# Linear attention schedule: scores one quad behind the features, and a bound with constants

## The edit

The scores of a quad (steps 1 and 2) move from one round behind its features to three, its product with v from three rounds behind to five. The values of a sequence (`DPRE` step 2), the drains (`DDR`) and the output product (`DFIN`) move two rounds later to match, and stage E begins 20 rounds behind D in place of 18. E's bound on the maxima reads two constants in place of one constant and a tile of constants, which is no longer made.

```diff
     for b in range(B):
         d = 4 + PAIRS * b
-        e = d + 18
+        e = d + 20
         items.append((d - 4, 5, "XT", (b,), 1))
-        items.append((d - 2, 5, "DPRE", (b,), (0, 0, 2)))
-        items += [(d - 1 + 2 * i, (3, 2, 4, 3), "QUAD", (b, i), (0, 1, 1, 3)) for i in range(QUADS)]
-        items += [(d + 5 + 4 * c, 5, "DDR", (b, c), 1) for c in range(KC)]
-        items.append((d + 10, 5, "DFIN", (b,), 4))
+        items.append((d - 2, 5, "DPRE", (b,), (0, 0, 4)))
+        items += [(d - 1 + 2 * i, (3, 2, 4, 3), "QUAD", (b, i), (0, 3, 3, 5)) for i in range(QUADS)]
+        items += [(d + 7 + 4 * c, 5, "DDR", (b, c), 1) for c in range(KC)]
+        items.append((d + 12, 5, "DFIN", (b,), 4))
...
-        low_e = sbp("lowE", [P, 2 * TT])
...
-            pool.e.memset(low_e[:, :], -lim).then_inc(s_vone, 1)
...
-                dve.wait_ge(s_vone, 4)
+                dve.wait_ge(s_vone, 3)
...
-                    dve.wait_ge(s_vone, 4)
-                    dve.mark(dve.e.scalar_tensor_tensor(out=top[:, :], in0=top[:, :], scalar=lim, in1=low_e[:, :], op0=ALU.min,
-                                                        op1=ALU.max))
+                    dve.mark(dve.e.tensor_scalar(top[:, :], top[:, :], lim, -lim, ALU.min, ALU.max))
```

## The program it belongs to

```python
# D: 16 heads of width 16, 64 features; q, k, v = x @ Wqkv.T + bqkv
qp = relu(einsum('bhtd,hdm->bhtm', q, proj))
kp = relu(einsum('bhtd,hdm->bhtm', k, proj))
aw = einsum('bhtm,bhsm->bhts', qp, kp) * mask          # causal
out = (aw @ v) / (aw.sum(-1) + 1e-6)
x = layernorm(x + out @ Wout.T + bout)
# E: 16 heads of width 16; q from x, k and v from the context
attn = clip(einsum('bhqd,bhkd->bhqk', q, k) * scale, -1e4, 1e4)
x = layernorm(x + (softmax(attn) @ v) @ Wo + bo)
```

## The kernel as it stood

| | |
|---|---|
| time before, median of 3 | 1526.42 us (1521.41 to 1531.93) |
| profiled execution, its own time | 1516.86 us |
| its span | 1514.9 us |
| mean granted TensorE clock | 0.934 |
| PE busy | 1323.2 us (87%) |
| DVE busy | 900.9 us (59%) |
| POOL busy | 809.4 us (53%) |
| ACT busy | 568.6 us (38%) |

### One profiled run, no edit

One profiled execution on the slowest core, in us unless ns is written; L12 is line 12 of the kernel. 1 busy time (PEld: TensorE's weight loads), 2 busy tenths in 40 slices (PEclk: granted clock), 3 DMA queues, 4 the chain that ended last, 5 costly groups with the idle time before them and its releaser, 6 DMA issues.

```text
span 1514.9 us, 23226 instructions
## 1 busy us (share of the span) xinstructions
PE 1323.2 (87%) x9071; PEld 1122.4 (74%) x9071; DVE 900.9 (59%) x1729; ACT 568.6 (38%) x1171; POOL 809.4 (53%) x762
## 2 busy tenths in 40 slices
PE   6996999999999999967898988987683699999990
PEld 6995788888888888845666766765562599999990
DVE  4666522722442452234777676787674588888886
ACT  3566211211211121033344543444331466666652
POOL 4443666666666576332232434334543678888852
PEclk9997999999999999998999999999785799999995
DMA  5100333333233233113223316215400756656615
GB/s 172 38 17 6 104 96 118 97 98 97 84 105 95 79 111 98 35 52 94 63 89 124 85 41 124 71 55 124 107 20 7 268 211 220 221 213 224 216 63 166
DMA packets 58044, 163.23 MB, mean 108 GB/s; under 512 B 10598, under 2 KB 26185, under 8 KB 50000
## 3 DMA queue, kind: packets, MB, share of 16 engines
q1 hardware_dynamic: 45760, 100.13, 23.4%
q0 software_dynamic: 12176, 61.63, 11.5%
HBM read 136.47 MB, written 27.08 MB: 108 GB/s over the span
## 4 chain that ended last, share of the span: by engine, by line
PE 70%; DVE 13%; DMA 6%; ACT 4%; issue 3%; SPq 2%; POOL 1%; ACTq 0%; POOLq 0%; DVEq 0%
PE bank L387 15%; PE bank L388 15%; PE bank L389 15%; PE bank L1215 9%; PE bank L395 5%; PE bank L976 3%; SPq L716 2%; PE bank L1057 2%; DMA xt_hi<-split_qk 2%; DVE topE L1719 2%; DVE shiftE L1728 2%; DMA split_qk<-qk_lo 1%; PE bank L1044 1%; PE bank L1133 1%; ACT x_tok L435 1%
## 5 line engine op out<-in xcount | busy, mean ns | idle before, releaser
L1592 DVE CAST hid_hi<-bank 128x512 fp32r<-128x512 f32 x96 | 66.4, 692 | 251.9 <-ACT bank L1330 250.8
L519 POOL TENSOR_TENSOR wpiece_lo<-wraw,wpiece_hi 128x1024 fp32r<-128x1024 f32 x88 | 211.1, 2399 | 7.3
L387 PE MATMUL bank<-hid_hi,wpiece_lo 128*128 128x512 f32 x512 | 199.2, 389 | 0.0
L388 PE MATMUL bank<-hid_lo,wpiece_hi 128*128 128x512 f32 x512 | 199.2, 389 | 0.0
L389 PE MATMUL bank<-hid_hi,wpiece_hi 128*128 128x512 f32 x512 | 199.2, 389 | 0.0
L517 POOL TENSOR_SCALAR wpiece_hi<-wraw 128x1024 fp32r<-128x1024 f32 x88 | 94.1, 1069 | 156.6 <-PE bank L389 128.7
L1330 ACT ACTIVATE bank<-bank,ffn_scales 128x512 f32<-128x512 f32 x64 | 42.4, 662 | 301.4 <-PE bank L389 301.4
L635 POOL TENSOR_SCALAR staging<-staging 128x1024 f32<-128x1024 f32 x64 | 66.8, 1044 | 132.6 <-ACT staging L1415 132.4
L1415 ACT ACTIVATE staging<-bank 128x512 f32<-128x512 f32 x128 | 70.1, 596 | 115.0 <-PE bank L1133 82.8
L1472 ACT ACTIVATE gf<-bank,w1raw 128x256 f32<-128x256 f32 x184 | 77.3, 471 | 91.8 <-PE bank L389 90.9
L387 PEld LDWEIGHTS bank<-hid_hi,wpiece_lo 128*128 128x128 f32 x512 | 96.1, 188 | 20.2
(11 more groups left out here) (337 smaller groups left out, 3698.0 us busy)
## 6 DMA issues: line engine op xcount, KB each, us to landing
wraw<-in_C_w SPq DMA_DIRECT2D x88, 512.0 KB, 3.6
split_qk<-qk_hi SPq DMA_DIRECT2D x64, 128.0 KB, 2.4
split_qk<-qk_lo SPq DMA_DIRECT2D x64, 128.0 KB, 2.4
xt_lo<-split_qk SPq DMA_DIRECT2D x8, 1024.0 KB, 5.4
xt_hi<-split_qk SPq DMA_DIRECT2D x8, 1024.0 KB, 7.4
yc<-y_rows SPq DMA_DIRECT2D x16, 256.0 KB, 6.2
ctx_raw<-in_ctxT SPq DMA_DIRECT2D x16, 192.0 KB, 4.3
xraw<-in_xT SPq DMA_DIRECT2D x8, 256.0 KB, 3.3
```

The source lines that it names most:

```text
L387: pe.e.matmul(o, sl, mh, start=start and i == 0, stop=False)
L388: pe.e.matmul(o, sh, ml, start=False, stop=False)
L519: pool.e.tensor_tensor(pair[1], raw, f(pair[0]), ALU.subtract).then_inc(done, 1)
```

## Timing with the edit

The kernel now needs 1.1% more time.

The changed kernel takes 1540.52 us (median of 10 runs, 1529.6 to 1549.73) against 1524.79 us before (10 runs, 1515.78 to 1531.93). The ratio is 1.0106, with a 95% interval of 1.007 to 1.0143: slower by about 16 us. The two profiled executions lie 22.5 us apart (1514.9 and 1537.4 us); the one of before was itself some 8 us under its median, so not every microsecond between the two traces belongs to the change.

A forecast was written before the change was run, and what follows sets the result against it. It took D alone to be bound by a 4.67 us quad chain with exposed ReLU, and both attentions by the banks' fixed turn. 6.7 less 1.1 plus 2 saved about 7.5 us, giving 1519 us, range 1507 to 1530.

The forecast's parts named there:

- With both attentions the turn of the banks stays, so the waits stay: Stages D and E together: wide banks keep their turn with older scores, so PE's 24.6 us in 20 waits stay.
- The forecast of 7.5 us saved: Whole kernel: 6.7 less 1.1 plus 2, about 7.5 us or 0.5% saved.
- a chance of a gain: Steady rounds: moving D's projections away from E's might shorten them, the way to much faster; no row showed it.
- The 6.7 us of waits for the ReLU mostly go: D alone: the new quad's ReLU runs beside the old quad's scores; 6.7 us in 7 waits should mostly go.
- 6.7 less 1.1: Before E's first pair: 6.7 us of ReLU waits saved, less about one quad's features, 1.08 us, added ahead.
- The bound gives 2 us: E's bound on the maxima: median unchanged at 163 ns, long cases up to 1279 ns shrink somewhat, 2 us on the path.
- The way to slower that was named: E's start: held by q and k's store and reload, no gain in D alone, 4.67 us added, 1531 us.

## Afterwards

### Why the prediction was wrong

**The main cause.** In the changed kernel TensorE (PE) waits longer for a transfer. Stage E's q and k are stored to HBM and read back in another layout before a sequence's first pair of scores. The change moved stage D's projections of q and k two rounds earlier against stage E, out of the stretch between E's q and that pair. PE lost 3.0 us of work with which it had bridged the transfer. GpSimd's indirect writes of slot codes, which stood behind the same work, now begin 5.7 us after q in each of the last four sequences, where it had been 5.7 to 7.7 us, onto the end of the stores. PE's waits for the reload grew from 18.5 us in 3 to 38.4 us in 6, in one trace of each kernel. With the reload left out from the third sequence on, the kernel before and the changed one took 1508.8 and 1509.93 us; with only the indirect writes moved behind the reload, 1508.93 and 1511.94 us. Of the 16 us between the schedules, 1 and 3 are left by these medians (5 by the means of the second pair). So the loss lies in the wait for the reload, and most of it needs the indirect writes beside the stores.

**"With both attentions the turn of the banks stays, so the waits stay."** The sentence is right about the banks: that wait was 24.6 us in 20 and is 20.4 us in 17. The step that failed is what was taken from it, that the steady rounds as a whole are unchanged. The forecast of 7.5 us saved put the waits for the reload from the fifth sequence on, 18.5 us in the trace before, at no change; they came to 32.5 us, and the kernel lost 16 us. A step list shifts more than the steps that are meant: features can go ahead only if the projections and the transposes before them do, and these had been covering another transfer. The prediction saw that the projections move away from E's, but took it for a chance of a gain. It was a loss: with the projections and their transposes alone moved one round earlier, the kernel took 1.0058 times before, where the whole schedule took 1.0118 times on the same chip.

**"The 6.7 us of waits for the ReLU mostly go."** The mechanism was right and the size was not. The quad's chain lost the ReLU (4.14 us from one quad to the next, where it had been 4.74), and E's first k came 1.7 us sooner. But 4.9 us of waits for the ReLU stayed in two places, one of 3.8 us where ACT stood behind the store of k, and the first pair then waited 4.8 us for its data. Net gain at the first pair: about 2 us, where 6.7 less 1.1 was expected.

**"The bound gives 2 us."** No row of the prediction showed how much of the bound's long cases lay on the path, and it gave nothing that can be measured. Its median went from 163 to 170 ns, the long cases stayed, and the schedule with the old bound took 1.0118 times before, against 1.0106 with the new one.

**The way to slower that was named**, that the store and reload of q and k hold the start of E and 4.67 us of rounds come on top, named the right transfer at the wrong place. E's start did meet it, but came 2 us sooner all the same; the cost came at the start of the later sequences, with 32.5 of the 38.4 us from the fifth on. The 1531 us that were named for this way lay outside the stated range of 1507 to 1530.

**What stays open.** How the 16 us divide between the lost work and the earlier start of the indirect writes was not measured outright: moving the projections changes both. The runs bound it. In the fourth sequence of the changed kernel the work was lost but the writes began 8.3 us after q, and PE did not wait; and with the writes out of the way 3 to 5 us are left between the schedules, by medians and by means. Why moving the projections alone costs only about half of the loss is not shown, nor why the way differs between sequences whose writes start alike: in the seventh they began 5.7 us after q in both kernels and the data came at 19.0 and 21.9 us. Four more microseconds of waits for `qk_raw`, ScalarE's copy of E's projections (5.6 to 9.5 us), came with the change, but cost nothing that shows once the reload is out of the way.

### What to carry to other kernels

In a common step list, write down what stands between the start and the use of every transfer before moving anything: work that seems to belong to another stage may be the cover of a round trip through HBM. When a wait for a transfer is long, compare its way with that of an undisturbed one (here 13 us against 19 to 27) before asking for more cover; here moving the small writes that ran beside it brought back more time than the change had lost, with no more cover. A wait that the prediction can name is not the only one that a shift of rounds touches, so compare the list of steps inside each such stretch, before and after.

### What the runs showed of the hardware

Four small indirect writes by GpSimd beside a store and reload of q make both slower. The reload took 4.9 us at the median and at most 6.5 us to land with the writes out of its way; with them beside it, it took up to 14.4 us in the changed kernel and 19.4 us with the projections alone moved. It was issued, once the stores had landed, 12.4 and 13.6 us after q in two sequences of the changed kernel, in place of about 8 in the first three. The indirect writes themselves took long, in the view of the tile slot_codes of the kernel before, and of the same kernel with the writes moved behind the reload:

```profile
DMA to landing us min/median/max: 3.8/6.4/23.0
```

```profile
DMA to landing us min/median/max: 3.2/5.7/14.3
```

So the writes take nearly as long at the median without the reload beside them, and the longest is shorter.

The Trainium skill, page "DMA: Bandwidth & Descriptors", section "Queues, rings and completion order", states that each DMA engine takes turns between the queues that it has work for, a packet at a time, and that a completion increment "lands only after every earlier write from that SDMA engine, across its queues". By that rule the stores and the reload would be reported complete only behind slow small writes of the other queue; the later landings beside the writes agree with it, but no run here separates it from the sharing of the engines.

Taking the collision away made the kernel before faster as well, by 0.73% (ratio 0.9927), though its schedule was not otherwise touched.
